# Constants sent first with mask and self-loops inside, biases in one transfer, new instruction orders and zero products on TensorE

## What was changed

1. The self-loop column (8 floats) and the node mask (8 bytes) become columns of the constants; their two transfers go, and what waited for them waits for the constants.
2. ScalarE issues its transfers ahead of its table load (`ld@0 rg@0 tb@0` for `tb@0 ld@0 rg@0`).
3. The biases come in one transfer of four rows for three transfers of one row.
4. All five orders but SyncE's are new.
5. TensorE gets ten products of zeros ahead of everything (`wu`, 512 columns each) and 107 between its steps (`kw:n`, n products; 128 columns each). Neither step was in the order before.

```diff
-CF = GRAPH_AT + G
-BIAS_ROWS = (0, 64, 96)
+LOOPS = GRAPH_AT + G
+NODES = LOOPS + B
+CF = NODES + B // 4
...
-    dg@0 kc@0 rk@0 lv@0 dg@1 kc@1 rk@1 qp@0 nr@0 lv@1 so1@0 q1@0 so1@1 q2@0 nr@1 qp@1 ss@0 g0:0-0@0 g0:0-1@0 va@0
-    g0:1-0@0 wp@0 q1@1 rk2@0 g0:1-1@0 g0:2-0@0 so2@0 g0:2-1@0 q2@1 mt@0 cr@0 g0:3-0@0 g0:3-1@0 yx@0 ptr@0 ss@1 ym:1@0
-    ymx:0@0 ym:0@0 wr:0@0 ymx:1@0 va@1 yb:0@0 yb:1@0 g0:0-0@1 rk2@1 yc:0@0 yc:1@0 g0:0-1@1 g0:1-0@1 mt@1 g0:1-1@1
-    so2@1 b1@0 g0:2-0@1 b2x@0 b2@0 g0:2-1@1 cr@1 g0:3-0@1 g0:3-1@1 yx@1 g2:0@0 ptr@1 g2:1@0 ymx:0@1 ym:0@1 ymx:1@1
-    yb:0@1 ym:1@1 yb:1@1 yc:0@1 wr:1@0 wr:2@0 yc:1@1 ck@0 b3@0 wr:0@1 wr:1@1 b1@1 b2x@1 b2@1 ds@0 wr:2@1 g2:0@1 g2:1@1
-    hx@0 hr:0@0 b3@1 ds@1 hr:4@0 hr:6@0 hr:8@0 hr:1@0 x2s@0 hr:5@0 hr:2@0 hr:3@0 x2s:0@1 hr:7@0 c4@0 hx@1 c6@0 hr:0@1
-    hr:4@1 hr:6@1 hr:8@1 hr:1@1 hr:5@1 hr:2@1 hr:3@1 hr:7@1 x2s:1@1 c4:0@1 c4:1@1 c6:0@1 c6:1@1"""
+    wu:0@0 wu:1@0 wu:2@0 wu:3@0 wu:4@0 wu:5@0 wu:6@0 wu:7@0 wu:8@0 wu:9@0 dg@0 kc@0 rk@0 kw:3@0 qp@0 lv@0 dg@1 nr@0
+    q1@0 so1@0 kc@1 q2@0 qp@1 rk@1 ss@0 g0:0-0@0 va@0 q1@1 g0:0-1@0 g0:1-0@0 rk2@0 g0:1-1@0 q2@1 lv@1 g0:2-0@0 wp@0
+    so2@0 g0:2-1@0 ss@1 g0:3-0@0 cr@0 mt@0 g0:3-1@0 nr@1 so1@1 ptr@0 yx@0 ym:1@0 ymx:0@0 wr:0@0 ym:0@0 va@1 yb:0@0
+    ymx:1@0 g0:0-0@1 yc:0@0 yb:1@0 g0:0-1@1 g0:1-0@1 yc:1@0 mt@1 rk2@1 g0:1-1@1 g0:2-0@1 so2@1 b1@0 b2x@0 g0:2-1@1
+    b2@0 ck@0 cr@1 g0:3-0@1 g0:3-1@1 yx@1 g2:0@0 ptr@1 g2:1@0 ymx:0@1 ym:0@1 ymx:1@1 yb:0@1 ym:1@1 yb:1@1 yc:0@1
+    wr:1@0 wr:2@0 yc:1@1 ds@0 wr:0@1 b3@0 b1@1 b2x@1 kw:6@1 b2@1 kw:5@0 hx@0 wr:1@1 hr:0@0 wr:2@1 g2:0@1 g2:1@1 hr:4@0
+    hr:6@0 hr:8@0 hr:1@0 hr:5@0 hr:2@0 ds@1 b3@1 hr:3@0 kw:48@0 hr:7@0 x2s@0 c4@0 x2s:0@1 kw:14@1 hx@1 kw:10@0 c6@0
+    hr:0@1 hr:4@1 hr:6@1 hr:8@1 hr:1@1 hr:5@1 hr:2@1 hr:3@1 hr:7@1 x2s:1@1 c4:0@1 c4:1@1 kw:16@1 c6:0@1 kw:5@1 c6:1@1"""
...
-    tb@0 ld@0 rg@0 rke@0 rke@1 qo@0 k1@0 pm@0 ab@0 pl@0 lg@0 ac@0 e0:0-0@0 asq@0 e0:0-1@0 vt@0 qo@1 e0:1-0@0 rl@0
...
+    ld@0 rg@0 tb@0 rke@0 qo@0 pm@0 k1@0 pl@0 ab@0 qo@1 ac@0 e0:0-0@0 vt@0 asq@0 e0:0-1@0 pm@1 e0:1-0@0 rl@0 pl@1
...
-    bz@0 ms@0 nb@0 gt@0 cd@0 ol@0 dg@0 nb@1 la@0 bi:0@0 pl@0 cd@1 fl@0 P@0 gt@1 em@0 ol@1 la@1 fl@1 dg@1 pl@1 P@1 f1@0
...
+    bz@0 ms@0 nb@0 bi:0@0 dg@0 cd@0 gt@0 ol@0 nb@1 la@0 pl@0 fl@0 P@0 dg@1 f1@0 em@0 h0:0-4@0 ng@0 cd@1 h0:4-8@0 dr@0
...
+        graph_at, own_loop, mask8 = consts_at[:, GRAPH_AT:LOOPS], consts_at[:, LOOPS:NODES], consts_at[:, NODES:CF].bitcast(U8)
...
-                sp.dma_start(own_loop[:, :], adj_diag).then_inc(loops_in, 16)
...
-                    new(ring[which][:, :], all_zero[:, :], to_graphs(all_zero[:, :]))
+                    new(ring[which][:, 0:128], all_zero[:, :], all_zero[:, :])
...
                 act.dma_start(consts_at[:, :], consts).then_inc(consts_in, 16)
                 act.dma_start(wpre[:, 0:128], w_pre[:, 0:128]).then_inc(w_pre_in, 16)
                 act.wait_ge(bias_zero, 1)
-                for row in range(3):
-                    act.dma_start(flat(bias[BIAS_ROWS[row]:BIAS_ROWS[row] + 1, :, :]), biases[row:row + 1, :]).then_inc(bias_in, 16)
-                act.dma_start(mask8[:, :], node_mask).then_inc(mask_in, 16)
+                act.dma_start(bias[0:128:32, :, :], biases.rearrange("r (k d) -> r k d", k=4)).then_inc(bias_in, 16)
...
-                pool.wait_ge(mask_in, 16)
+                pool.wait_ge(consts_in, 16)
...
-                dve.wait_ge(bias_in, 48)
+                dve.wait_ge(bias_in, 16)
...
+        laid["consts"][:, LOOPS:NODES] = np.diagonal(adj[mine], axis1=1, axis2=2).T
+        laid["consts"][:, NODES:CF] = np.ascontiguousarray(a["nodemask"][mine].view(np.uint8).T).view(np.float32)
```

More of the change, by code:

```diff
@@ L191 @@
-    hx@0 hr:0@0 b3@1 ds@1 hr:4@0 hr:6@0 hr:8@0 hr:1@0 x2s@0 hr:5@0 hr:2@0 hr:3@0 x2s:0@1 hr:7@0 c4@0 hx@1 c6@0 hr:0@1
-    hr:4@1 hr:6@1 hr:8@1 hr:1@1 hr:5@1 hr:2@1 hr:3@1 hr:7@1 x2s:1@1 c4:0@1 c4:1@1 c6:0@1 c6:1@1"""
-SCALAR_ORDER = """
-    tb@0 ld@0 rg@0 rke@0 rke@1 qo@0 k1@0 pm@0 ab@0 pl@0 lg@0 ac@0 e0:0-0@0 asq@0 e0:0-1@0 vt@0 qo@1 e0:1-0@0 rl@0
[L195 to L200, removed]
+    wu:0@0 wu:1@0 wu:2@0 wu:3@0 wu:4@0 wu:5@0 wu:6@0 wu:7@0 wu:8@0 wu:9@0 dg@0 kc@0 rk@0 kw:3@0 qp@0 lv@0 dg@1 nr@0
@@ new lines @@
+    hr:6@0 hr:8@0 hr:1@0 hr:5@0 hr:2@0 ds@1 b3@1 hr:3@0 kw:48@0 hr:7@0 x2s@0 c4@0 x2s:0@1 kw:14@1 hx@1 kw:10@0 c6@0
+    hr:0@1 hr:4@1 hr:6@1 hr:8@1 hr:1@1 hr:5@1 hr:2@1 hr:3@1 hr:7@1 x2s:1@1 c4:0@1 c4:1@1 kw:16@1 c6:0@1 kw:5@1 c6:1@1"""
+SCALAR_ORDER = """
+    ld@0 rg@0 tb@0 rke@0 qo@0 pm@0 k1@0 pl@0 ab@0 qo@1 ac@0 e0:0-0@0 vt@0 asq@0 e0:0-1@0 pm@1 e0:1-0@0 rl@0 pl@1
+    e0:1-1@0 rk2e@0 e0:2-0@0 lg@0 k2@0 sd@0 e0:2-1@0 rke@1 sg@0 wx@0 mts@0 bx@0 e0:3-0@0 e0:3-1@0 pte@0 ab@1 k1@1
+    yme:0@0 wv:0@0 ac@1 asq@1 yse:0@0 yme:1@0 vt@1 rl@1 e0:0-0@1 yse:1@0 sd@1 e0:0-1@1 e0:1-0@1 n0q@0 rt:0@0 rk2e@1
+    mts@1 e0:1-1@1 e0:2-0@1 b1e@0 k2@1 e0:2-1@1 n1q@0 rt:1@0 e0:3-0@1 sg@1 e0:3-1@1 pf@0 e2:0@0 pte@1 e2:1@0 yme:0@1
+    pf@1 yme:1@1 yse:0@1 yse:1@1 wv:1@0 n0q@1 rt:0@1 dse@0 wv:2@0 b1e@1 wv:0@1 b3e@0 n1q@1 rt:1@1 wv:1@1 wv:2@1 e2:0@1
+    e2:1@1 dse@1 c2e:0@0 c2e:1@0 n2q@0 b3e@1 rt:2@0 n3q@0 rt:3@0 c2e:0@1 c2e:1@1 n2q:0@1 rt:2-0@1 n2q:1@1 rt:2-1@1
+    n3q:0@1 rt:3-0@1 n3q:1@1 rt:3-1@1"""
@@ L201 @@
 SYNC_ORDER = "ld@0 st@0 st@1"
 VECTOR_ORDER = """
-    bz@0 ms@0 nb@0 gt@0 cd@0 ol@0 dg@0 nb@1 la@0 bi:0@0 pl@0 cd@1 fl@0 P@0 gt@1 em@0 ol@1 la@1 fl@1 dg@1 pl@1 P@1 f1@0
-    h0:0-4@0 h0:4-8@0 ng@0 h0:8-13@0 dr@0 ws@0 f2@0 we@0 bi:1@0 tr:0-0-4@0 s2@0 h2:0-3@0 tr:0-4-7@0 tr:0-7-10@0 em@1
-    ng@1 tr:1-0-4@0 tr:1-4-7@0 tr:1-7-10@0 dr@1 we@1 h0:0-4@1 h2:3-7@0 h2:7-11@0 h0:4-8@1 h0:8-13@1 nx:0@0 tr:0-0-4@1
-    tr:0-4-7@1 s2@1 tr:0-7-10@1 h2:0-3@1 nx:1@0 r1@0 r2@0 tr:1-0-4@1 tr:1-4-7@1 h2:3-7@1 h2:7-11@1 tr:1-7-10@1
@@ new lines @@
+    h0:8-13@0 ws@0 we@0 gt@1 bi:1@0 ol@1 tr:0-0-4@0 la@1 pl@1 f2@0 fl@1 ng@1 s2@0 tr:0-4-7@0 P@1 h2:0-3@0 em@1
+    tr:0-7-10@0 h2:3-7@0 tr:1-0-4@0 h2:7-11@0 dr@1 tr:1-4-7@0 tr:1-7-10@0 h0:0-4@1 h0:4-8@1 we@1 h0:8-13@1 nx:0@0
+    tr:0-0-4@1 s2@1 tr:0-4-7@1 ck@0 tr:0-7-10@1 nx:1@0 r1@0 r2@0 h2:0-3@1 tr:1-0-4@1 tr:1-4-7@1 h2:3-7@1 tr:1-7-10@1
+    h2:7-11@1 so:0-6@0 so:6-12@0 so:12-18@0 so:18-24@0 so:24-30@0 so:30-36@0 nx:0@1 so:36-42@0 so:42-48@0 wg:0@0
+    so:48-54@0 nx:1@1 r1@1 r2@1 so:54-60@0 wg:4@0 wg:6@0 so:60-66@0 wg:8@0 wg:1@0 wg:5@0 wg:2@0 wg:3@0 so:0-6@1
@@ L211, with adj_kernel @@
+    so:6-12@1 so:12-18@1 so:18-24@1 so:24-30@1 so:30-36@1 wg:7@0 so:36-42@1 so:42-48@1 wg:0@1 so:48-54@1 so:54-60@1
+    nx:2@0 wg:4@1 wg:6@1 so:60-66@1 wg:8@1 wg:1@1 wg:5@1 wg:2@1 wg:3@1 wg:7@1 nx:3@0 nx:2-0@1 nx:2-1@1 nx:3-0@1
+    nx:3-1@1"""
 GPSIMD_ORDER = """
-    cs@0 sk@0 odd@0 sk@1 f3@0"""
-def adj_kernel(nc, adj_cols, x_t, adj_diag, node_mask, w_pre, w_rest, biases, consts, sel_rows, tables, out):
+    cs@0 sk@0 sk@1 odd@0 f3@0"""
+def adj_kernel(nc, adj_cols, x_t, w_pre, w_rest, biases, consts, sel_rows, tables, out):
@@ L258, in adj_kernel @@
         wmm = sb("wmm", [128, 3 * D])
-        mask8 = sb("mask8", [128, B], U8)
-        own_loop = sb("own_loop", [128, B])
         odd_case = sb("odd_case", [128, 2, B])
@@ L277, in adj_kernel @@
         cap0 = consts_at[0:KR0, CAP_COL:CAP_COL + 1]
-        graph_at = consts_at[:, GRAPH_AT:CF]
+        graph_at, own_loop, mask8 = consts_at[:, GRAPH_AT:LOOPS], consts_at[:, LOOPS:NODES], consts_at[:, NODES:CF].bitcast(U8)
         onesb = ones_row[:, 0:1]
@@ L357, in adj_kernel @@
         sums = [x[:, :, 0:2 * D].rearrange("p g (k d) -> p g k d", k=2) for x in yms]
-        w_pre_in, w_rest_in, bias_in, mask_in, loops_in = (sem(n) for n in (
-            "w_pre_in", "w_rest_in", "bias_in", "mask_in", "loops_in"))
+        w_pre_in, w_rest_in, bias_in = (sem(n) for n in ("w_pre_in", "w_rest_in", "bias_in"))
         adj_in = [sem(f"adj_in{b}") for b in range(TURNS)]
@@ L1273, in odd @@
             def odd(t):
-                pool.wait_ge(mask_in, 16)
-                pool.wait_ge(loops_in, 16)
                 pool.wait_ge(consts_in, 16)
@@ L1761, in constants @@
     f[0:KR0, CAP_COL] = np.repeat(CAP0 + (0,), G)
-    f[0:KR0, GRAPH_AT:] = at[0:KR0, None] % G == np.arange(G)
+    f[0:KR0, GRAPH_AT:LOOPS] = at[0:KR0, None] % G == np.arange(G)
     r = np.zeros((128, W0), np.float32)
@@ L1816 @@
         "w_rest": two.reshape(2 * D, -1),
-        "biases": np.stack([np.concatenate([a[k] for k in ("L0_gnn_b_pre", "L0_gnn_b_post", "L1_gnn_bias", "L2_gnn_b2")])] * 3),
+        "biases": np.stack([np.concatenate([a[k] for k in ("L0_gnn_b_pre", "L0_gnn_b_post", "L1_gnn_bias", "L2_gnn_b2")])] * 4),
         "consts": consts,
@@ L1821 @@
     }
-    order = ("adj_cols", "x_t", "adj_diag", "node_mask") + tuple(shared)
+    shared["biases"][1] = 0.0
+    order = ("adj_cols", "x_t") + tuple(shared)
     per_core = []
@@ L1827 @@
                     x_t=x[mine].reshape(B // 2, 2, N, D).transpose(1, 3, 0, 2).reshape(2 * D, B // 2, N),
```

(4 more changed lines are left out.)

## What the kernel has to compute

```python
x = _layernorm(x + _L0_gnn_ref(x, adj, W_pre, b_pre, W_post, b_post))  # neighbours' mean, max, min, std, times 3 degree scales
x = _layernorm(x + _L1_gnn_ref(x, adj, weight, bias))                  # adj @ (x @ W) + bias
x = _layernorm(x + _L2_gnn_ref(x, adj, nodemask, W1, b1, W2, b2))      # dilated adjacency, three quantiles of the neighbours, MLP
x = _layernorm(x + _L3_gnn_ref(x, adj))                                # (adj + I) @ x / row sum
```

## Baseline

| | |
|---|---|
| time, median of 3 runs (lowest to highest) | 100.4 us (100.29 to 100.48) |
| profiled execution: its own time / span of its slowest core | 100.54 us / 98.8 us |
| spans of the 8 cores | 95.9 to 98.8 us |
| busy, slowest core | PE 75.3, DVE 66.4, ACT 59.5, POOL 10.3 us |
| first weights (`wpre`, ScalarE's queue), issue to landing | 9.1 us |
| constants (`consts_at`), issue to landing | 7.8 us |

### One profiled run, no edit

How to read it: one execution, slowest core, us unless ns; L and a number is a source line. 1 busy time by engine, 2 the same in 40 slices (tenths; PEclk the granted TensorE clock), 3 DMA queues, 4 the chain that set the end, 5 groups by cost and what they waited for, 6 DMA issues and landing times.

```text
span 98.8 us, 2025 instructions; the slowest of 8 cores (95.9 to 98.8 us)
## 1 busy us (share of the span) xinstructions
PE 75.3 (76%) x614; PEld 57.9 (59%) x618; DVE 66.4 (67%) x333; ACT 59.5 (60%) x207; POOL 10.3 (10%) x52
## 2 busy tenths in 40 slices
PE   0000599799998999999999996999979676996500
PEld 0000589586664898777656984775577456885400
DVE  6400067699748688428895998999999999500620
ACT  5000223896999999998947988585723250707710
POOL 6100045187700000000000000000000000000000
PEclk9999999999999999999999999999999985579965
DMA  1789400000000000000000000000000000000030
GB/s 33 246 195 306 159 2 0 0 3 7 3 0 3 0 0 0 0 7 0 0 0 3 0 0 7 0 0 0 10 3 0 0 0 0 7 0 0 3 111 12
DMA packets 2037, 2.77 MB, mean 28 GB/s; under 512 B 611, under 2 KB 1510, under 8 KB 2022
## 3 DMA queue, kind: packets, MB, share of 16 engines
q1 hardware_dynamic: 1584, 2.48, 8.4%
q10 hardware_dynamic: 438, 0.10, 0.6%
HBM read 2.32 MB, written 0.26 MB: 26 GB/s over the span
## 4 chain that ended last, share of the span: by engine, by line
PE 50%; DVE 22%; ACT 9%; DMA 8%; issue 4%; POOL 2%; ACTq 0%; POOLq 0%; DVEq 0%
PE pna L495 11%; PE pna L498 11%; PE ring L495 9%; DMA consts_at<-consts_dram 8%; DVE hot L1595 8%; DVE slot L1595 7%; PE rest L495 7%; PE adj L498 6%; PE adj L495 3%; PE ring L498 2%; ACT sq L1093 2%; DVE slot L1604 1%; PE rest L498 1%; DVE x L1564 1%; DVE hot L1604 1%
## 5 line engine op out<-in xcount | busy, mean ns | idle before, releaser
L498 PE MATMUL pna<-consts_at,adjT 128*128 128x1 f32 x16 | 3.7, 352 | 11.0 <-DMA consts_at<-consts_dram 11.0
L495 PE MATMUL ring<-hot,parts 128*128 128x328 bf16 (+1 forms) x45 | 10.4, 338 | 0.2
L1510 DVE TENSOR_TENSOR slot<-slot 128x32 f32<-128x32 f32 (+5 forms) x36 | 8.5, 288 | 2.4 <-ACT slot L1069 2.0
L498 PEld LDWEIGHTS pna<-consts_at,adjT 128*128 128x128 f32 x16 | 3.6, 327 | 11.0 <-issue 11.0
L1595 DVE TENSOR_TENSOR hot<-slot 128x32 f32<-128x32 f32 (+5 forms) x34 | 8.1, 270 | 1.1 <-ACT slot L1128 1.1
L1559 DVE RECIPROCAL st<-st 128x4 f32<-128x4 f32 (+1 forms) x10 | 1.7, 172 | 10.0 <-ACT st L1164 9.0
L1069 ACT ACTIVATE slot<-ring 128x512 f32<-128x512 f32 (+1 forms) x16 | 8.3, 538 | 0.1
L1595 DVE TENSOR_TENSOR slot<-slot 128x32 f32<-128x32 f32 (+5 forms) x34 | 8.4, 273 | 0.0
L1128 ACT ACTIVATE slot<-ring 128x384 f32<-128x384 f32 (+1 forms) x8 | 4.1, 507 | 3.7 <-PE ring L495 3.7
L495 PEld LDWEIGHTS ring<-hot,parts 128*128 128x128 bf16 x48 | 4.7, 98 | 2.6
L1372 DVE TENSOR_TENSOR gt<-adj,consts_at 128x56 bf16<-128x56 f32 x2 | 0.4, 208 | 8.1 <-PE adj L498 8.1
(11 more groups left out here) (257 smaller groups left out, 249.8 us busy)
## 6 DMA issues: line engine op xcount, KB each, us to landing
table<-tables_dram SPq DMA_DIRECT2D x1, 640.0 KB, 9.3
adjT<-adj_cols_dram SPq DMA_DIRECT2D x2, 256.0 KB, 3.9
weights<-w_rest_dram SPq DMA_DIRECT2D x1, 480.5 KB, 8.0
xT<-x_t_dram SPq DMA_DIRECT2D x2, 128.0 KB, 3.7
out_dram<-xo SPq DMA_DIRECT2D x2, 128.0 KB, 1.9
pcol<-sel_rows_dram SPq DMA_DIRECT2D x1, 210.0 KB, 6.2
wpre<-w_pre_dram ACTq DMA_DIRECT2D x1, 64.0 KB, 9.1
wpre<-w_pre_dram SPq DMA_DIRECT2D x1, 64.0 KB, 8.5
```

The costliest lines, as they stand in the source:

```text
L495: return nc.tensor.matmul(*a, start=False, stop=True, skip_group_check=True, **k)
L498: return nc.tensor.matmul(*a, start=True, stop=True, skip_group_check=True, **k)
L1510: mark((what, t.n, h), V.tensor_tensor(dst, dst, src, ALU.max))
```

## On the chip

The kernel now needs 6.6% less time.

The kernel takes 94.15 us (median of 4 runs, 93.83 to 94.58) against 100.44 us for the kernel before beside it: ratio 0.934, 95% interval 0.923 to 0.945.

The account below looks back on a forecast made before the run. Bound by its start, then TensorE to about 60 us, VectorE's sort to 82 us, then TensorE again. 100.4 - 6.0 - 0.9 + 0.3 + 0.3 = 94.1 us; predicted 94.0 us, range 91.8 to 96.5.

Parts of the forecast that it names:

- The start: TensorE's first product, at 11.01 us before: could start about 6.7 us earlier, of which 6.0 us was kept as gain.
- all the rest together: Everything but the earlier start: 0.9 us gained from the clock, 0.3 us charged for zero products, 0.3 us lost to new orders.
- the constants: Transfer releasing the first product: issued at about 0.73 us instead of 3.04, landing near 4.3 us; the shift reaches the end.
- the first weights: Next on the constants' queue: land near 7 us, needed some 2 us after the start, so only 6.0 us was kept.
- The clock near the end: Slices of 81 to 88 us: full clock gives back about 1.6 us; 0.9 us counted for the 107 zero products.
- The cost: 107 zero products between TensorE's steps: 65 ns each, 7 us in all, nearly all inside waits; 0.3 us charged.
- The new orders: Engines' step orders: 0.3 us lost, since laid for an earlier start and may wait on transfers.
- The ten products ahead: Zero products ahead of TensorE's first step: end before 4 us and cost nothing; no gain counted.

## Afterwards

### Why the prediction came out, and where its steps did not

The forecast was 94.0 us (91.8 to 96.5), faster, and the kernel took 94.15 us. The total was right. Several of its terms were not, and that their errors cancelled is luck. The start was to bring 6.0 us and brought 4.1 to 4.3 us; all the rest together was to bring 0.3 us and brought some 2 us (from 96.18 us with all transfer changes to 94.15 us).

**The main cause: the constants.** The prediction said that TensorE's start waited for the constants, issued behind a table load and a full queue, and that the shift would reach the end. Both hold. Issuing them ahead of the table load, alone in the kernel before, took it from 100.83 to 96.76 us, two thirds of the whole gain of 6.3 us; the stages behind the first product stayed as they were within 0.4 us on the mean of the cores.

**The size of that term was off: 6.0 us forecast, 4.1 to 4.3 us measured.** It was taken from one core, the one whose first product came at 11.01 us. The eight cores of before started at 8.96 to 11.01 us, mean 9.87, and start at 5.36 on the mean now: 4.5 us. The second reason is that the first products need the adjacency too, and it came later on some cores once the constants went out beside it. It released VectorE at 3.48 to 4.60 us before, at 3.75 to 6.47 us with the transfers alone changed, and there the core with the latest one started at 6.74 us. Why it comes later is not shown. The forecast had also held back some gain for the first weights, expected to land near 7 us. They land 4.3 us after an issue at 1.18 us, so near 5.5 us, and on cores 0 and 2 the products with them came at 7.06 and 8.09 us, released by other work.

**The clock near the end: 0.9 us forecast for the 107 zero products between the steps, less 0.3 us for their cost.** Without them the changed kernel took 97.48 us, so they are worth 3.3 us in it. The forecast priced the fall that the old orders had: the last stretch, from ScalarE's first to its last result of L2's first MLP product (`hT`), took 11.20 us before and takes 9.00 after. The new orders leave TensorE with a harder wait: without zeros it stood nearly still for 2 us (0.02 us busy in 70 to 72 us), the clock was at its lower level from about 74 us on (0.56 in 74 to 78 us, 0.50 in 78 to 82 us), and the stretch took 12.63 us. The cost was sized well: the longest block, 48 of them, took 2.85 us, 59 ns each, and held the product behind it back by some 0.3 us.

**The new orders: forecast as 0.3 us lost.** This is the step that failed outright. Added to the transfers and the ten products ahead, without the 107 zeros, they took the kernel from 95.42 to 97.48 us, 2.1 us lost. Added where the 107 are, they took it from 95.83 to 94.15 us, 1.7 us won. In this second pair the ratios' intervals overlap (0.941 to 0.961 and 0.923 to 0.945), but the mean span of the cores was 91.9 to 92.6 us in the four executions with the old orders and 89.2 to 90.3 us in the four with the new ones. Neither half is good alone. The zeros in the old orders gave 2.59 us in the last stretch and cost 2.54 us ahead of it, because TensorE reached the longest block of them, 48 products, only when the product behind it could have run: that product began 3.1 us after the value that it needs from VectorE was ready, against 0.4 us without the zeros. The new orders without zeros lose more clock. In the whole change the 48 begin 2.45 us before that value is ready, and cost some 0.3 us. That is the interaction the sum could not hold, since it added terms priced each on its own.

**The ten products ahead: forecast to end before 4 us, to cost nothing, and with no gain counted.** They last 4.45 us on core 2 and end at 5.71 us, later than the adjacency, which had released VectorE at 4.83 us. On six of eight cores they brought the first eight products from 1.84 us to 0.95 to 1.02 us, and with them the mean of the cores is 1.9 us better in the profiled executions (the mean span is 89.2 to 90.3 us in the four executions with them, 91.0 to 91.4 us in the four without). In the metric it is 94.15 against 94.63 us, which these runs do not tell from nothing: three cores run their products at the long durations up to 14 to 16 us, and one of them sets the time. The Trainium skill, "TensorE: Matmul & The Clock Gate", Part 1: The HAM clock gate, states that TensorE's default state is throttled and that activity releases it, and gives 426.7 ns between the starts of 512-column products when cold against 215.7 ns when warm. The trace agrees: on core 2 two weight loads of the ten begin at 4.22 and 4.65 us, 430 ns apart. An estimate from that figure of the Trainium skill, ten times 426.7 ns, is 4.3 us.

What stays open: which of the 107 zeros hold the clock (only all of them were taken away), and why, after the same ten products, three of the eight cores still have the long durations until 14 to 16 us of the span.

### What to carry to other kernels

Ask for the earliest transfer what releases the first product on every core, and put its issue ahead of anything its queue's engine does for itself; size the gain from all cores, not the slowest. Filler products belong only where the engine would truly be waiting: compare the time at which the filler starts with the time at which the value behind it is ready, and place them after the orders are fixed. When two parts of a change act on one wait, price them together, not as a sum.

### What the runs showed of the hardware

Equal products took two durations at the start while the granted clock in the records read the same. In the kernel before it reads 1.00 from 0 to 80 us on core 2, and yet eight products of the adjacency with the constants took 1.83 us there and 0.95 us on core 0 of the changed kernel, and four with the first weights 1.06 against 0.61 us. TensorE had done nothing ahead of them in the kernel before. Where the records do show the fall, the long durations go with it: on core 1 of the changed kernel the eight products of the second turn took 1.86 us at 10.05 us, where the clock read 0.50, and 1.05 us on core 0, where it read 1.00. So the long durations at the start are most likely the lower clock too, though no record says it. The Trainium skill, "TensorE: Matmul & The Clock Gate", section "Seeing it yourself", warns that the clock events in such traces can be unreliable; these rows agree, and the durations of equal products are the better witness.

A clock that had risen did not always stay. On core 1 of the changed kernel the eight first products took 1.02 us, TensorE was then busy 1.34 of the 2 us from 8 to 10 us, and the next stretches read 0.50. The stretches of core 1: us, busy (instructions) of PE, PEld, DVE, ACT, POOL, then the granted clock, the DMA share, GB/s.

```profile
0.00:8.00 8.00, 5.75 (x29) 2.73 (x29) 2.72 (x13) 3.69 (x5) 1.94 (x19) 1.00 0.69 174
8.00:10.00 2.00, 1.34 (x8) 1.22 (x8) 1.46 (x7) 0.36 (x2) 1.13 (x4) 0.63 0.96 292
10.00:12.00 2.00, 2.00 (x10) 1.87 (x11) 1.31 (x8) 0.86 (x3) 1.32 (x7) 0.50 0.46 172
...
16.00:20.00 4.00, 4.00 (x33) 2.53 (x30) 3.25 (x13) 3.82 (x11) 1.96 (x7) 1.00 0.02 4
```

That core ended 4 us behind core 0. Its clock came back between 15 and 16 us. Core 7 had a shorter fall (0.63 from 8 to 10 us, 0.52 from 10 to 12 us, then 1.00) and ended at 88.3 us. What made the clock fall after the eight quick products is not shown.
